# Decoder layer on eight cores: long GpSimd instructions issued as pieces of at most 256 elements a partition

## The chip, the cores and the metric

One Trainium2 chip, all 8 cores, one launch. A core has TensorE (PE), whose weight loads (PEld) overlap its matmuls, VectorE (DVE), ScalarE (ACT), GpSimd (POOL) and SyncE (SP), which here issues the DMAs. They run side by side and wait for each other through semaphores. The time is device microseconds of the slowest core; lower is better. No core speaks to another.

## The reference

Four batches of 256 tokens of width 256 pass one layer. In its core:

```python
x = _layernorm(x + _L0_attn_ref(x, Wq, Wk, Wv, Wg, Ws, Wo, g_norm_weight))   # 16 heads, 64 slots
x = _layernorm(x + _L0_xattn_ref(x, ctx_2048, ...))                          # 8 groups of 2 heads
x = _layernorm(x + _L0_ffn_ref(x, w_gate, w_up, w_down))                     # ternary weights
```

The first attention is a gated linear attention with two passes over 64 memory slots: `p = exp(s - z)` with a running `z = cumlogsumexp(s)`, `softmax(q . sum(k p))`, then that against `sum(p v)`, an RMS norm, a gate `g * sigmoid(g)` and `Wo`. The second has self attention over the 256 tokens and cross attention over 1601 context rows. Its queries, keys and values come from inputs rounded to fp8, `div_clamp_fp8(ln(x), in_scale)`, times weights with a scale; queries and keys are normed over their 128 features, `(q - mean) * rsqrt(var + eps) * w + b`; both results are rounded to fp8 and projected by `wproj`. The feed-forward rotates by a Hadamard matrix and quantises to 8 bits around ternary weights.

## The kernel before, in words

Each pair of cores has one batch, and each core of a pair finishes 128 of its 256 tokens. Where fp32 exactness is wanted a matrix is held as two fp32r parts, `hi` (ScalarE's copy, rounded) and `lo` (what is left, `raw - hi`), and a product is three matmuls (`three`, L135 to L137: hi hi, lo hi, hi lo), or two where one side is exact. Making the `lo` of weights and of the context is GpSimd's work: one `tensor_tensor` subtract for a whole tile.

`attention_abc` runs 4 steps of two head pairs each (i = 0 to 3). GpSimd's list in a step: product `R`; `lo` of the context (1601 elements a partition, steps 0 and 1) or, in step 3, the first group's weights of the second attention; `lo` of the next `w_vg` (2048), of `wo` (1024); the root `rms` (L272, in the last step L299, two halves); `lo` of `w_sqk` (1536).

`attention_two` runs 8 groups (g = 0 to 7; f = g + 1 is the group that is prepared meanwhile). For f: GpSimd scales the raw weights (`scale_group`, L694), ScalarE makes `wb_hi`, GpSimd `wb_lo` (`low_group`, L721) in two parts, "own" (six of eight head blocks, 1536) and "ctx" (512). TensorE projects queries and keys (`inputs`) and the context in four units (`x_projected`); VectorE takes sums of squares (`x_stats`) and mean and variance of `qk_raw` (`inputs_stats`, ending in `qk_mv`, L1178). GpSimd takes roots by a power of -0.5 (`qk_roots`, `x_roots`: `rx`, L885), centres `qk_raw` (L875) and scales it (L880, `qk_normed`), both 768 elements. VectorE scales `kx_raw` by `rx` (L1156), TensorE turns both (L1415 for `kx_raw`), VectorE ends with `qk_lo` (L1186), and the scores of group f may begin. For g: the row maxima, exponentials, TensorE's turning of `probs_self` (L1442) and `probs_cross`, `pT_lo` on VectorE (L1221), the values, and the rounding to fp8 (`round_fp8_halfway` on VectorE with `e_self` L665 and L667, `round_fp8_finish` on GpSimd with `wide_self` L673 and `cat_self` L675). `x_own` (L1239) adds the projection of g - 1 and frees the small PSUM bank in which group 3 also sums three weight sizes (L1539).

The order on each engine is the order of the code: every engine executes its own list, written out by hand, and stands at a wait until its semaphore is reached. So an instruction that is late on VectorE or GpSimd makes all behind it late. Semaphores rise once per tile, after its last instruction.

## Time and profile before

| | before |
|---|---|
| median of 3 runs | 455.56 us (455.24 to 457.16) |
| profiled execution | 455.89 us, slowest core's span 454.1 us (core 2; the others 446.8 to 451.3) |
| TensorE busy | 381.4 us, 84% of the span, mean clock 0.941 |
| VectorE busy | 342.6 us, 75%, 666 instructions |
| ScalarE busy | 253.5 us, 56% |
| GpSimd busy | 234.1 us, 52%, 229 instructions |
| DMA | 31.35 MB, 69 GB/s in the mean |

The first attention takes the first 131 us of core 2, the second until about 427, the feed-forward the rest. The clock is the granted clock of TensorE as a share of full speed: 1.00 is 2.4 GHz, 0.50 is 1.2 GHz. Times in the rows below are microseconds from the span's start, durations beside them; "idle before" is the time an engine stood still just before the instruction, and the arrow names the instruction whose end let it go. A duration is from the start that the profiler notes to the end, so time in which an instruction has started but cannot proceed counts in it.

### The profile page before, as it was taken

Reading aid. Unit: us, or ns where it says so; the run is one execution under the profiler, and the core shown is the slowest. Engines: PE = TensorE matmul, PEld = TensorE weight load, DVE = VectorE, ACT = ScalarE, POOL = GpSimd, SP = SyncE. Lnnn points to the kernel's source line nnn. Section 1 sums busy time; section 2 is a strip of 40 time slices with the busy share of each in tenths; the row PEclk is TensorE's granted clock in tenths of the full one; section 3 lists DMA queues with packets and bytes.
Section 4 is the critical chain, followed back from the end, with each engine's and each line's share of the span. In section 5 each row is a group of like instructions: output and inputs, shape, how many; then the busy total and the mean of one; then the engine's idle time right before and its main releaser. Section 6 shows DMA issues by size and latency. Waiting matters only on the chain. (4 is left out here: it accounts for less than half of the span.)

```text
span 454.1 us, 7204 instructions; the slowest of 8 cores (446.8 to 454.1 us)
## 1 busy us (share of the span) xinstructions
PE 381.4 (84%) x2708; PEld 348.6 (77%) x2708; DVE 342.6 (75%) x666; ACT 253.5 (56%) x451; POOL 234.1 (52%) x229
## 2 busy tenths in 40 slices
PE   2997999997695787779989988989989989978482
PEld 2997888986585776669889877979889879967341
DVE  2366768696758877878988989798988988886544
ACT  3427263625217155847578676577778876665132
POOL 1526758255612378647728637627728633661230
PEclk9999999998779598989999999899999999998877
DMA  8822343010006202005005005001121201001000
GB/s 220 268 71 73 146 158 139 2 48 0 1 3 233 93 0 94 0 2 214 19 1 232 0 1 231 3 1 46 64 124 46 104 14 48 1 0 48 1 0 12
DMA packets 7377, 31.35 MB, mean 69 GB/s; under 512 B 2096, under 2 KB 2224, under 8 KB 5040
## 3 DMA queue, kind: packets, MB, share of 16 engines
q1 hardware_dynamic: 7344, 30.91, 19.1%
q8 instruction: 21, 0.34, 0.3%
q14 instruction: 12, 0.10, 0.1%
HBM read 30.77 MB, written 0.13 MB: 68 GB/s over the span
## 5 line engine op out<-in xcount | busy, mean ns | idle before, releaser
L135 PE MATMUL b_slot<-wb_hi,ctx_features_hi 128*128 128x256 f32 (+1 forms) x208 | 60.6, 291 | 5.2 <-DVE pT_lo L1221 4.1
L136 PE MATMUL b_slot<-wb_lo,ctx_features_hi 128*128 128x256 f32 (+1 forms) x208 | 59.3, 285 | 0.0
L137 PE MATMUL b_slot<-wb_hi,ctx_features_lo 128*128 128x256 f32 (+1 forms) x208 | 58.8, 283 | 0.0
L721 POOL TENSOR_TENSOR wb_lo<-wb_raw,wb_hi 128x1536 fp32r<-128x1536 f32 (+1 forms) x16 | 38.8, 2431 | 13.4 <-ACT wb_hi L715 13.4
L135 PEld LDWEIGHTS b_slot<-wb_hi,ctx_features_hi 128*128 128x128 f32 (+1 forms) x208 | 39.2, 189 | 6.4 <-DVE pT_lo L1221 5.1
L1017 ACT ACTIVATE probs_cross<-b_slot,mxx 128x1024 f32<-128x1024 f32 (+1 forms) x32 | 29.4, 926 | 19.8 <-DVE mxx L1203 19.8
L1199 DVE TENSOR_REDUCE mxp<-b_slot 128x1 f32<-128x1024 f32 (+1 forms) x32 | 30.9, 986 | 12.0 <-PE b_slot L137 12.0
L885 POOL TENSOR_TENSOR rx<-ssq,neg_half 128x8 f32<-128x8 f32 (+1 forms) x16 | 23.4, 1464 | 31.1 <-DVE ssq L1140 31.1
L137 PEld LDWEIGHTS b_slot<-wb_hi,ctx_features_lo 128*128 128x128 f32 (+1 forms) x208 | 39.2, 188 | 0.0
L136 PEld LDWEIGHTS b_slot<-wb_lo,ctx_features_hi 128*128 128x128 f32 (+1 forms) x208 | 39.0, 188 | 0.0
L1221 DVE TENSOR_TENSOR pT_lo<-b_slot,pT_hi 128x1024 fp32r<-128x1024 f32 (+1 forms) x32 | 32.5, 1018 | 7.8 <-ACT pT_hi L1032 7.2
L958 ACT ACTIVATE kx_sq<-b_slot 128x512 f32<-128x512 f32 (+1 forms) x32 | 16.5, 517 | 38.8 <-PE b_slot L137 38.8
L1032 ACT ACTIVATE pT_hi<-b_slot 128x1024 fp32r<-128x1024 f32 (+1 forms) x32 | 27.0, 866 | 14.7 <-PE b_slot L1463 14.7
L135 PE MATMUL b_slot<-pT_hi,vx_hi 128*128 128x256 f32 (+1 forms) x104 | 30.6, 294 | 3.5 <-DVE pT_lo L1221 2.5
L1463 PE MATMUL b_slot<-ident,probs_cross 128*128 128x128 f32 (+1 forms) x208 | 29.5, 291 | 2.2 <-DVE kx_lo L1162 1.2
L135 PE MATMUL b_slot<-kx_hi,qk_hi 128*128 128x512 f32 x64 | 23.9, 373 | 6.2 <-DVE qk_lo L1186 6.0
L136 PE MATMUL b_slot<-pT_lo,vx_hi 128*128 128x256 f32 (+1 forms) x104 | 29.1, 279 | 0.0
L137 PE MATMUL b_slot<-pT_hi,vx_lo 128*128 128x256 f32 (+1 forms) x104 | 29.0, 279 | 0.0
L1156 DVE TENSOR_TENSOR kx_raw<-kx_raw,rx 128x1024 f32<-128x1024 f32 (+2 forms) x24 | 28.0, 1192 | 1.2 <-POOL rx L885 1.1
L1463 PEld LDWEIGHTS b_slot<-ident,probs_cross 128*128 128x128 f32 (+1 forms) x208 | 25.6, 151 | 4.2 <-DVE kx_lo L1162 1.5
L694 POOL TENSOR_SCALAR wb_raw<-wb_raw,head_scale 128x256 f32<-128x256 f32 (+1 forms) x64 | 28.1, 459 | 0.0
L268 POOL TENSOR_TENSOR w_vg_lo<-vg_raw,w_vg_hi 128x2048 fp32r<-128x2048 f32 x4 | 18.2, 4545 | 17.2 <-ACT w_vg_hi L312 17.2
(319 smaller groups left out, 1330.6 us busy)
## 6 DMA issues: line engine op xcount, KB each, us to landing
wb_raw<-dram_w_group SPq DMA_DIRECT2D x8, 1024.0 KB, 7.4
vg_raw<-dram_abc_vg SPq DMA_DIRECT2D x4, 1024.0 KB, 6.9
wp_raw<-dram_w_proj SPq DMA_DIRECT2D x8, 512.0 KB, 3.3
sqk_raw<-dram_abc_sqk SPq DMA_DIRECT2D x3, 768.0 KB, 5.0
wo_raw<-dram_abc_wo SPq DMA_DIRECT2D x4, 512.0 KB, 4.7
ff_raw<-dram_w_gate SPq DMA_DIRECT2D x2, 1024.0 KB, 5.1
ff_raw<-dram_w_up SPq DMA_DIRECT2D x2, 1024.0 KB, 5.1
ff_raw<-dram_w_down SPq DMA_DIRECT2D x2, 1024.0 KB, 5.1
```

The lines of the kernel that those rows point to most:

```text
L135: pe.matmul(out, lh, rh, start=first, stop=False, **kw)
L136: pe.matmul(out, lh, rl, start=False, stop=False, **kw)
L137: return pe.matmul(out, ll, rh, start=False, stop=last, **kw)
L694: last = pool.tensor_scalar(heads, heads, wb["head_scale"][:, kd, j:j + 1], 1.0, ALU.mult, ALU.mult)
L721: pool.tensor_tensor(wb["w"][1][:, :, heads], wb["raw"][g % 2][:, :, heads], wb["w"][0][:, :, heads].bitcast(F32), ALU.subtract).then_inc( ...
L885: pool.tensor_tensor(rx[:, t0:t1], ssq[:, t0:t1], neg_half[:, 0:t1 - t0], ALU.pow).then_inc(s["x_rms"], 1)
L1017: sl.release(act.activation(probs_x[:, n, k0:k1], flat(at("C", g, n, i))[:, 0:k1 - k0], ACT.Exp, bias=mxx[:, n:n + 1], accum_out=smp[:, n, ...
L1032: act.activation(pT[m % 2][0][0:r, 0:n].rearrange("p t n -> p (t n)"), flat(at("T", g, m))[0:r, 0:n * 2 * P], ACT.Copy).then_inc(s["pT_hi" ...
L1156: last = dve.tensor_tensor(kx_raw[0:r, a:a + n], kx_raw[0:r, a:a + n], rx[0:r, a:a + n].unsqueeze(2).broadcast_to([r, n, P]), ALU.mult)
L1199: dve.tensor_reduce(mxp[:, n, i:i + 1], flat(at("C", g, n, i))[:, 0:k1 - k0], AX.X, ALU.max).then_inc(s["max_part"], 1)
L1221: sl.release(dve.tensor_tensor(lo, flat(at("T", g, m))[0:r, 0:n * 2 * P], hi.bitcast(F32), ALU.subtract), "T", g, m)
L1463: last = pe.transpose(ps[0:r, (i * HPG + n) * P:(i * HPG + n + 1) * P], probs_x[:, n, t * P:t * P + r], ident[:])
```

## The change

Eight places on GpSimd that worked on a whole tile in one instruction now work on it in slices of at most 256 elements a partition, with the semaphore on the last. The diff shows `w_sqk`; `w_vg`, the context, `wo` and `wp` use `low_part` in the same way, and `qk_normed` is cut as the centring is. The arithmetic is the same; no instruction of another engine changes, and no DMA.

```diff
+def in_pieces(n, size=256):
+    return [slice(c, min(c + size, n)) for c in range(0, n, size)]
+
+def low_part(pool, low, raw, high):
+    for c in in_pieces(raw.shape[-1]):
+        last = pool.tensor_tensor(low[:, c], raw[:, c], high[:, c].bitcast(F32), ALU.subtract)
+    return last
...
-                pool.tensor_tensor(flat(w_sqk[1]), flat(sqk_raw), flat(w_sqk[0]).bitcast(F32), ALU.subtract).then_inc(s["sqk_split"], 1)
+                low_part(pool, flat(w_sqk[1]), flat(sqk_raw), flat(w_sqk[0])).then_inc(s["sqk_split"], 1)
...
 def low_group(pool, wb, g, part):
...
-    pool.tensor_tensor(wb["w"][1][:, :, heads], wb["raw"][g % 2][:, :, heads], wb["w"][0][:, :, heads].bitcast(F32), ALU.subtract).then_inc(wb["split_" + part], 1)
+    for kd in range(KD):
+        for h in range(heads.start, heads.stop, 2):
+            low, raw, high = (z[:, kd, h:h + 2].rearrange("p h n -> p (h n)") for z in (wb["w"][1], wb["raw"][g % 2], wb["w"][0]))
+            last = pool.tensor_tensor(low, raw, high.bitcast(F32), ALU.subtract)
+    last.then_inc(wb["split_" + part], 1)
...
-                pool.tensor_tensor(qk_raw[:], qk_raw[:], qk_mv[:, :, 0].unsqueeze(2).broadcast_to([P, 6, P]), ALU.subtract).then_inc(s["qk_centred"], 1)
+                for n in range(0, 6, 2):
+                    last = pool.tensor_tensor(qk_raw[:, n:n + 2], qk_raw[:, n:n + 2], qk_mv[:, n:n + 2, 0].unsqueeze(2).broadcast_to([P, 2, P]), ALU.subtract)
+                last.then_inc(s["qk_centred"], 1)
...
```

GpSimd's list in the first attention, from the context split of step 0 to the next split of `w_sqk`. Before:

```order
L281 TENSOR_TENSOR ctx_features_lo<-c_stage,ctx_features_hi 128x1601
L268 TENSOR_TENSOR w_vg_lo<-vg_raw,w_vg_hi 128x2048
L290 TENSOR_TENSOR wo_lo<-wo_raw,wo_hi 128x1024
L272 TENSOR_TENSOR rms<-ss,neg_half 128x8
L264 TENSOR_TENSOR w_sqk_lo<-sqk_raw,w_sqk_hi 128x1536
```

The same place of GpSimd's list now:

```order
L113 TENSOR_TENSOR ctx_features_lo<-c_stage,ctx_features_hi 128x256 x6
L113 TENSOR_TENSOR ctx_features_lo<-c_stage,ctx_features_hi 128x65
L113 TENSOR_TENSOR w_vg_lo<-vg_raw,w_vg_hi 128x256 x8
L113 TENSOR_TENSOR wo_lo<-wo_raw,wo_hi 128x256 x4
L284 TENSOR_TENSOR rms<-ss,neg_half 128x8
L113 TENSOR_TENSOR w_sqk_lo<-sqk_raw,w_sqk_hi 128x256 x6
```

The five tiles stay in their order; the context is seven instructions, `w_vg` eight, `wo` four.

GpSimd's list in group 1 of the second attention, from the "own" weights of group 3 to their "ctx" part. Before:

```order
L721 TENSOR_TENSOR wb_lo<-wb_raw,wb_hi 128x2x768
L673 TENSOR_TENSOR wide_self<-y_self,e_self 128x256
L675 TENSOR_TENSOR cat_self<-wide_self,e_self 128x256
L874 TENSOR_TENSOR qk_rstd<-qk_mv,neg_half 128x6
L875 TENSOR_TENSOR qk_raw<-qk_raw,qk_mv 128x768
L885 TENSOR_TENSOR rx<-ssq,neg_half 128x8
L880 TENSOR_TENSOR qk_raw<-qk_raw,qk_rstd 128x768
L885 TENSOR_TENSOR rx<-ssq,neg_half 128x5
L721 TENSOR_TENSOR wb_lo<-wb_raw,wb_hi 128x2x256
```

The same place of GpSimd's list now:

```order
L736 TENSOR_TENSOR wb_lo<-wb_raw,wb_hi 128x256 x6
L685 TENSOR_TENSOR wide_self<-y_self,e_self 128x256
L687 TENSOR_TENSOR cat_self<-wide_self,e_self 128x256
L890 TENSOR_TENSOR qk_rstd<-qk_mv,neg_half 128x6
L892 TENSOR_TENSOR qk_raw<-qk_raw,qk_mv 128x256 x3
L905 TENSOR_TENSOR rx<-ssq,neg_half 128x8
L899 TENSOR_TENSOR qk_raw<-qk_raw,qk_rstd 128x256 x3
L905 TENSOR_TENSOR rx<-ssq,neg_half 128x5
L736 TENSOR_TENSOR wb_lo<-wb_raw,wb_hi 128x256 x2
```

Between the same short instructions the two weight splits are six and two instructions, the two passes over `qk_raw` three each. L736 is `low_group`'s new line, L892 and L899 those of the two passes.

## Rows read from the trace of the kernel before

The rows are of core 2, the slowest, but for group 5.

**Rows 1.** Windows, columns PE, PEld, DVE, ACT, POOL busy, clock, DMA share, GB/s.

```profile
203.00:236.00 33.00, 30.71 (x239) 28.80 (x238) 29.80 (x63) 23.40 (x46) 19.97 (x21) 1.00 0.21 81
269.00:302.00 33.00, 29.13 (x222) 27.57 (x221) 26.87 (x60) 20.27 (x42) 19.95 (x21) 0.95 0.20 80
```

**Rows 2.** Waits of TensorE: engine, line, releaser, total us, times, longest.

```profile
PE b_slot L135 <- DVE pT_lo L1221: 6.6, 6, 1.8
...
PE b_slot L1442 <- POOL probs_self L921: 1.9, 1, 1.9
...
PE a_slot L135 <- POOL w_vg_lo L268: 1.7, 1, 1.7
```

**Rows 3.** Timeline, TensorE: start, us, instruction, [idle before <-releaser].

```profile
161.44 0.69 PE L1415 MATMUL b_slot<-ident,kx_raw 128*128 128x128 f32 x5 [1.57 <-DVE kx_raw L1156]
...
198.36 0.50 PE L135 MATMUL b_slot<-kx_hi,qk_hi 128*128 128x512 f32 x1 [2.07 <-DVE qk_lo L1186]
...
221.50 0.39 PE L135 MATMUL b_slot<-wb_hi,ctx_features_hi 128*128 128x256 f32 x1 [1.03 <-DVE pT_lo L1221]
...
284.09 0.57 PE L1539 MATMUL b_slot<-wsum,ones 128*128 128x3 f32 x2 [2.53 <-DVE x_own L1239]
```

**Rows 4.** Timeline, VectorE.

```profile
53.01 2.17 DVE L463 TENSOR_TENSOR ok<-ok,mx 128x512 f32<-128x512 f32 x1
...
115.60 3.72 DVE L496 TENSOR_SCALAR ss<-ss 128x4 f32<-128x4 f32 x1
...
148.41 1.67 DVE L673 TENSOR_TENSOR ff_raw<-probs_cross 128x512 f32<-128x512 bf16 x1
...
150.72 1.22 DVE L1156 TENSOR_TENSOR kx_raw<-kx_raw,rx 128x1024 f32<-128x1024 f32 x1
...
157.92 0.17 DVE L1178 TENSOR_SCALAR qk_mv<-qk_mv 128x6 f32<-128x6 f32 x1
...
189.38 1.47 DVE L665 TENSOR_SCALAR e_self<-y_self 128x256 uint16<-128x256 uint16 x1
...
194.56 2.07 DVE L1184 CAST qk_hi<-q_full 128x512 fp32r<-128x512 f32 x1
...
215.00 2.08 DVE L1178 TENSOR_SCALAR qk_mv<-qk_mv 128x6 f32<-128x6 f32 x1
...
223.99 2.48 DVE L1156 TENSOR_TENSOR kx_raw<-kx_raw,rx 128x1024 f32<-128x1024 f32 x1
```

**Rows 5.** Timeline, VectorE of core 3.

```profile
114.09 1.36 DVE L496 TENSOR_SCALAR ss<-ss 128x4 f32<-128x4 f32 x1
```

**Rows 6.** Timeline, GpSimd.

```profile
116.85 2.44 POOL L290 TENSOR_TENSOR wo_lo<-wo_raw,wo_hi 128x1024 fp32r<-128x1024 f32 x1
...
192.83 4.93 POOL L721 TENSOR_TENSOR wb_lo<-wb_raw,wb_hi 128x1536 fp32r<-128x1536 f32 x2
...
213.53 3.52 POOL L721 TENSOR_TENSOR wb_lo<-wb_raw,wb_hi 128x1536 fp32r<-128x1536 f32 x1 [1.60 <-ACT wb_hi L715]
217.81 0.67 POOL L673 TENSOR_TENSOR wide_self<-y_self,e_self 128x256 f32<-128x256 bf16 x1 [0.76 <-DVE e_self L667]
218.56 0.68 POOL L675 TENSOR_TENSOR cat_self<-wide_self,e_self 128x256 fp32r<-128x256 f32 x1
219.19 1.33 POOL L874 TENSOR_TENSOR qk_rstd<-qk_mv,neg_half 128x6 f32<-128x6 f32 x1
220.50 1.47 POOL L875 TENSOR_TENSOR qk_raw<-qk_raw,qk_mv 128x768 f32<-128x768 f32 x1
222.32 1.64 POOL L885 TENSOR_TENSOR rx<-ssq,neg_half 128x8 f32<-128x8 f32 x1 [0.35 <-DVE ssq L1140]
223.92 1.47 POOL L880 TENSOR_TENSOR qk_raw<-qk_raw,qk_rstd 128x768 f32<-128x768 f32 x1
```

**Rows 7.** Groups by form, GpSimd: busy us, mean ns, idle before.

```profile
L268 POOL TENSOR_TENSOR w_vg_lo<-vg_raw,w_vg_hi 128x2048 fp32r<-128x2048 f32 x4 | 18.2, 4545 | 17.2 <-ACT w_vg_hi L312 17.2
...
L919 POOL TENSOR_TENSOR wait_carrier<-sms 128x1 f32<-128x1 f32 x8 | 1.6, 194 | 48.1 <-DVE sms L1194 48.1
```

More of the change, by code:

```diff
@@ L879, in qk_normed @@
                 pool.wait_ge(s["qk_centred"], f + 1)
-                pool.tensor_tensor(qk_raw[:], qk_raw[:], qk_rstd[:].unsqueeze(2).broadcast_to([P, 6, P]), ALU.mult).then_inc(s["qk_normed"], 1)
+                for n in range(0, 6, 2):
+                    last = pool.tensor_tensor(qk_raw[:, n:n + 2], qk_raw[:, n:n + 2], qk_rstd[:, n:n + 2].unsqueeze(2).broadcast_to([P, 2, P]), ALU.mult)
+                last.then_inc(s["qk_normed"], 1)
             def x_roots(f, i):
```

8 lines of the change are left out of this document (4 added, 4 removed).

## The prediction

> **What bounds the kernel now.** I read the idle times of TensorE first. In the steady groups of the second attention the stretch of group 1 (203 to 236 us) has TensorE busy 30.71 of 33 us at clock 1.00, VectorE 29.80, GpSimd only 19.97; group 3's stretch (269 to 302) has 29.13 at clock 0.95 [rows 1]. So little is to be won but TensorE's idle 2.3 us a group, and the waits say whose it is: VectorE's `pT_lo` leads; GpSimd itself is named twice, with `w_vg_lo` (1.7 us) and `probs_self` (1.9) [rows 2]. The gaps that matter here, in order of time, are 1.57 us at 161.44, 2.07 at 198.36, 1.03 at 221.50 and 2.53 at 284.09, each ended by VectorE [rows 3]; the one at 221.50 comes back in groups 2, 4 and 5 with the same length, four in all.
>
> Then VectorE ahead of these gaps. The reader is to see one instruction with two durations. `qk_mv` (L1178, six numbers a partition) takes 0.17 us at 157.92 and 2.08 us at 215.00; `kx_raw` (L1156, 1024) takes 1.22 at 150.72 and 2.48 at 223.99 [rows 4]. Laid beside GpSimd's rows: `wb_lo` runs 213.53 to 217.05, and `qk_mv` ends at 217.08; the scaling of `qk_raw` runs 223.92 to 225.39, and `kx_raw` ends at 226.47, which is 1.08 after it [rows 6]. So a VectorE instruction with its inputs in SBUF stands still while a GpSimd instruction that reads SBUF is under way, until that one's end. I call this the hold. It takes 1.91 us of `qk_mv` and 1.26 of `kx_raw` in a group. VectorE is in order, so `pT_lo` behind `qk_mv` is late by as much, and TensorE's wait of 1.03 us at 221.50 is for `pT_lo`.
>
> By the Trainium skill (SBUF — State Buffer, § SBUF: two separate sides), VectorE and GpSimd share a port pair as an exclusive lock held for the whole instruction, whoever starts first. The trace agrees: 2.08 against 0.17 us [rows 4].
>
> **What a piece costs.** No row shows 256-element pieces in a run. From below: `cat_self` has 256 elements and the next instruction starts 0.63 us after it (218.56 to 219.19 [rows 6]). Eight of these are 5.04 us against 4.55 for the whole 2048 of `w_vg_lo` [rows 7]: 0.07 us for each added piece. From above: an instruction with one element takes 0.19 us [rows 7], and all of it might be added for each. I take 0.07, since that row has a piece's own size. Then 1536 elements (3.52 us [rows 6]) become 6 x 0.63 = 3.8, so +0.3; 2048 +0.5; 1024 (2.44 [rows 6]) +0.1; 768 in queries (1.47 [rows 6]) 3 x 0.63 = 1.9, so +0.4. The added pieces are 28 for `w_vg`, 15 `w_sqk`, 12 context, 12 `wo`, 48 `wb_lo`, 32 queries, 24 `wp`: 171. GpSimd gains 12 us of work (33 at 0.19); it has 13 free in each group of 33.
>
> The Trainium skill (GPSIMD Engine Reference, § 7) speaks against the change: many small reads cost about 102 cycles each, which do not overlap. As an estimate from that page, at 1.2 GHz and two reads a piece, that is 0.17 us a piece and 29 us for 171; no run here shows it yet, and the sum does not use it.
>
> **Does VectorE get in between two pieces?** This decides the gain. For it: at 194.56 `qk_hi` was held with two back-to-back `wb_lo` behind and before it (192.83, 4.93 us together) and ended at 196.63, before the second was done; the hold was let go at the boundary [rows 4, 6]. On core 3 the little `ss` at 114.09 waited 1.36 us, one boundary [rows 5]. Against it: on the profiled core the same `ss` at 115.60 took 3.72 us, past the boundary at 116.85 and through the whole of `wo_lo`, which ended at 119.29 [rows 4, 6]. I count the boundary as usually open. A hold by pieces is then 0 to 0.6 us, 0.3 in the mean.
>
> **The terms, by stage.**
> First attention, step 0. TensorE waits 1.67 us for `w_vg_lo` once [rows 2], which runs behind the context's split; both are cut: +0.5 (six added pieces at 0.07) and +0.5. So TensorE resumes 1.0 later. Behind it, `ok` at 53.01 (2.17 us, 512 elements [rows 4]) was held by `w_sqk_lo` and is less so now, and half comes back; steps 1 and 2 lose some 0.4 through `rms`, queued on GpSimd behind 18 pieces. Together +0.9 (end at 0.19 a piece: +3.5).
> End of first attention: `ss` at 115.60 gains up to 3, but `rms` (L299) stands behind `wb_lo` and `wo_lo` on GpSimd, which ended only at 119.29 [rows 6] and get 0.4 longer. 0 (from -0.9, as core 3's row would have it, to +1.0).
> Set-up of the second attention and group 0. The gap at 161.44 is for a `kx_raw` that is held by the centring of queries; a third of it is left to wait for: -1.0. One VectorE instruction of the input rounding (148.41, 1.67 us, 512 elements [rows 4]) is held by a 512-element `wb_lo`, now two pieces: -0.5, half of the hold. `probs_self`, which TensorE awaits (1.9 us [rows 2]), stands behind `wb_lo`: +0.3. At 189.38 `e_self` takes 1.47 and at 194.56 `qk_hi` 2.07, both ahead of the gap of 2.07 [rows 3, 4]; more than 2 us of the two are holds, but the queries' two passes before it are +0.9 and hold back ScalarE's copies: -1.0. Together -2.2 (-4 to -0.5).
> Groups 1, 2, 4, 5. `qk_mv` is held 0.3 instead of 1.91, so `pT_lo` is 1.6 early and the gap of 1.03 closes. What is late next is GpSimd's row: `wb_lo` +0.3 and some 0.2 for VectorE's instructions that now come between, but the wait of 0.76 before `wide_self` goes; centring +0.4, and the 0.35 before `rx` goes [rows 6]. So `rx` ends at about 223.9 as before; `kx_raw` is held one piece, 0.5 instead of 1.26, and ends at 225.7, where it was 226.47. TensorE, 1.03 early, wants it at about the same time. The scaling of queries now has `kx_raw` between its pieces and ends 1.5 later, still ahead of its transposes. The rest of the chain to `qk_lo` moves unchanged. 4 x -1.0 = -4.1 (at 0.19 a piece `kx_raw` is 0.6 later, and it is 4 x -0.4).
> Group 3. The gap of 2.53 is for `x_own` (L1239), four short instructions behind `qk_mv`: -1.7. After it the clock fell: 0.95 over group 3's stretch against 1.00 in group 1, where the gap was 1.03 [rows 1, 3]; that is 5% of 33 = 1.6 us, and a gap of 0.9 should keep the clock, with some doubt: -3.0 (-1.5 to -3.5).
> Groups 6, 7 and the feed-forward: 0; no split stands ahead of a wait there.
>
> Sum: +0.9 + 0 - 2.2 - 4.1 - 3.0 = -8.4. The profiled execution took 455.9 us (span 454.1 and 1.8 around it), 0.3 above the median of 455.56; so 447.5.
>
> **Rivals.**
> A. Boundary closed: VectorE loses each boundary to the next piece, as `ss` did on core 2. Where a run of pieces stands, the hold is as long as before plus the run's added time. Then `qk_mv` is late 0.3 more, five groups +0.4 each = 2; first attention +1.9 as nothing comes back; set-up +1.2: +5, about 460.5. It decides from the point where the stall of `qk_mv` stays near 2 us. Against it: core 3's row and `qk_hi`.
> B. Dear pieces: boundaries open, but 0.19 or more a piece. GpSimd, not VectorE, then sets `kx_raw`. +3.5 + 1.0 - 0.5 - 1.6 - 1.5 = +0.9 with all far ends together, 456.5; with half of them 452. For it: GpSimd's row from `wb_lo` to `rx` has only 1.1 us of waits in it [rows 6]. Against it: `cat_self`'s spacing. It decides from 0.12 a piece.
> C. More than forecast: the start's loss is won back (0), set-up and group 3 at their good ends: 0 - 4 - 4.1 - 3.5 = -11.6, and with core 3's 0.9 at the end of the first attention -12.5: 443. Against it: each end was set by GpSimd's own order.
> D. The holds are hidden anyway: VectorE is free earlier but TensorE waits for ScalarE's drains of x instead. ScalarE is busy 23.40 of 33 [rows 1]; this would leave half of the groups' 4.1 and some 1 less in group 3: -5.3, 450.5. Against it: the gaps' rows name VectorE.
>
> **How the numbers follow.** Forecast 0.50 (444 to 451.5 by itself), C 0.10, D 0.12, B 0.15, A 0.13. Faster by over 0.5% is below 453.3: forecast, C, D and a third of B = 0.77, less 0.03 for the forecast's own tail: 0.74. Within 0.5% (what a measurement of this kernel can barely tell): 0.12. Slower, above 457.8: A and 0.01 of B, 0.14. The range leaves out A and the far end of C: 443 to 456.5.
>
> **What would show it.** Right: `qk_mv` under 0.8 us and `kx_raw` under 1.9 in every group, pieces 0.6 to 0.7 apart, no gap at `pT_lo`, group 3's clock near 1.00, TensorE's wait for `w_vg_lo` 0.5 to 1.5 longer. Wrong: `qk_mv` still near 2 us (A); pieces 0.75 apart and TensorE's second wait on `kx_raw` longer than 1 (B); TensorE's gap at 221.50 now named ScalarE (D).

## The result and the profile after

The changed kernel takes 457.12 us (median of 20 runs, 454.5 to 458.1), the kernel before 455.34 us beside it (20 runs). The ratio is 1.0045 (95% interval 1.0029 to 1.0061): 1.8 us slower, just inside the 0.5% that was called no change, and outside the range of 443.0 to 456.5. Forecast was 447.5 us, faster.

The page of the changed kernel, busy time of each engine and, below it, TensorE's granted clock in 40 slices of the span:

```profile
PE 381.4 (84%) x2708; PEld 347.5 (77%) x2708; DVE 332.7 (73%) x666; ACT 253.1 (56%) x451; POOL 268.4 (59%) x400
...
PEclk9999899999969679599999999999999999999877
```

TensorE's busy time is the same to 0.1 us, and its clock is 9 tenths or more in the four slices (24 to 27) where group 3 lies. VectorE is busy 9.9 us less (342.6 before; on the other cores 0.7 to 9.7 less). GpSimd has 171 instructions more and is busy 34.3 us more (234.1 before). VectorE is not TensorE, so its 9.9 us are a gain only where TensorE waits for it.

The stretches of groups 1 and 3 with a margin ahead of them, as in [rows 1], columns PE, PEld, DVE, ACT, POOL, clock, DMA share, GB/s, core 2 of the changed kernel:

```profile
207.00:240.00 33.00, 31.03 (x241) 29.14 (x239) 28.97 (x64) 23.67 (x47) 22.82 (x34) 1.00 0.22 81
274.00:307.00 33.00, 30.47 (x238) 28.57 (x237) 28.02 (x64) 23.26 (x44) 23.08 (x34) 1.00 0.20 81
```

Group 3's clock is 1.00 where it was 0.95. GpSimd has gone from 20.0 to 22.8 us of 33.

TensorE's waits, as in [rows 2] (total us, times, longest):

```profile
PE b_slot L147 <- DVE pT_lo L1241: 5.8, 7, 1.4
PE a_slot L588 <- DVE og L514: 5.2, 1, 5.2
PE a_slot L147 <- POOL w_vg_lo L113: 4.9, 2, 3.5
...
PE b_slot L1462 <- POOL probs_self L941: 3.6, 1, 3.6
...
PE b_slot L154 <- ACT y_self L1045: 1.5, 5, 0.3
...
PE b_slot L1559 <- DVE x_own L1259: 1.3, 1, 1.3
```

The two waits that name GpSimd have grown, `w_vg_lo` from 1.7 us once to 4.9 in two, `probs_self` from 1.9 to 3.6. A wait of 0.3 that was not in the profile before stands in five groups, where the projection now waits for ScalarE's `y_self` copy. `x_own` has fallen from 2.5 to 1.3. Behind the first of the two waits for `w_vg_lo` the clock fell, which it had not done before (below).

**Where the time is, by stage.** Two marks can be read in every trace: the first matmul of the second attention, and the first of the scores of each group (`b_slot<-kx_hi,qk_hi`). The table has the median over the eight cores of the profiled execution, for every kernel of this study; a group's period is from its scores to the next group's, as the difference of these medians. These are medians of cores in one execution; the timed medians are of the slowest core, and go by themselves. For kernels whose first attention is the one before, the first column still runs from 128.0 to 129.3, so that column tells 1.3 us at best.

| kernel | second attention starts | from there to scores of group 1 | group 1 | group 2 | group 3 | group 4 | end | timed |
|---|---|---|---|---|---|---|---|---|
| before | 128.0 | 67.0 | 33.2 | 32.9 | 36.9 | 33.0 | 449.4 | |
| changed | 135.1 | 66.5 | 32.7 | 32.7 | 33.3 | 32.7 | 451.0 | 457.1 |
| e1_first | 134.3 | 67.1 | 33.2 | 33.0 | 37.2 | 32.9 | 455.9 | 461.5 |
| e4_second | 130.5 | 66.5 | 32.7 | 32.8 | 33.3 | 32.6 | 447.4 | 451.3 |
| e2_weights | 130.7 | 68.2 | 33.5 | 33.4 | 33.9 | 33.5 | 451.8 | 457.4 |
| e3_queries | 129.3 | 66.4 | 34.1 | 32.4 | 34.9 | 32.5 | 448.0 | 450.3 |
| e5_512 | 130.9 | 68.5 | 32.6 | 32.7 | 34.0 | 32.7 | 449.7 | 455.8 |
| e6_128 | 143.8 | 67.7 | 34.6 | 34.9 | 34.4 | 34.4 | 469.5 | 476.9 |
| e7_path | 131.2 | 65.7 | 32.7 | 32.8 | 33.3 | 32.7 | 447.1 | 452.6 |
| e9_group3 | 128.9 | 66.0 | 33.9 | 32.4 | 34.9 | 32.4 | 447.5 | 450.2 |
| e10_price | 134.5 | 69.0 | 33.6 | 34.8 | 38.5 | 33.4 | 463.6 | 469.7 |
| e11_order | 129.1 | 66.3 | 33.9 | 32.4 | 34.3 | 32.4 | 446.6 | 450.5 |
| e12_two | 128.4 | 67.0 | 32.2 | 32.4 | 33.8 | 32.3 | 444.2 | 451.9 |
| e13_both | 128.9 | 66.2 | 34.3 | 32.4 | 32.4 | 32.5 | 444.5 | 448.8 |
| e14_two_order | 128.5 | 67.0 | 32.3 | 32.3 | 32.4 | 32.3 | 443.9 | 449.9 |

The names: e1_first has the pieces in the first attention alone, e4_second in the second alone, e2_weights and e3_queries in one kind of the second's instructions each; e5_512 and e6_128 have other sizes; e7_path has two splits whole, e10_price the price and no pieces; e9_group3, e11_order, e12_two, e13_both and e14_two_order build on e3_queries.

The changed kernel starts its second attention 7.1 us late, and wins 5.5 us from there to the end, 3.6 of them in group 3. The other groups give 0.2 to 0.5 each, not 1.0. Group 3's clock fell on all eight cores before (core 2's stood at 0.95 in the mean of its stretch, [rows 1]) and falls on none now. (The kernel before was timed again with each set of runs: 455.3, 454.4, 455.1, 454.1 and 455.2 us.)

**What a piece costs.** GpSimd in the first attention, core 2 of the changed kernel:

```profile
41.46 5.52 POOL L113 TENSOR_TENSOR w_vg_lo<-vg_raw,w_vg_hi 128x256 fp32r<-128x256 f32 x8
```

Eight pieces take 5.52 us where the whole took 4.55 [rows 7]: 0.97 / 7 = 0.14 us for each added piece. The forecast had 0.07. Over 171 pieces that is 24 us of the 34.3 that GpSimd is busy longer.

And TensorE behind it (start, us, instruction, [idle before <-releaser]):

```profile
47.03 0.65 PE L147 MATMUL a_slot<-w_vg_hi,xT_hi 128*128 128x512 f32 x1 [3.51 <-POOL w_vg_lo L113]
...
74.79 0.50 PE L147 MATMUL a_slot<-w_vg_hi,xT_hi 128*128 128x512 f32 x1 [1.41 <-POOL w_vg_lo L113]
...
126.72 0.66 PE L588 MATMUL a_slot<-ident,og 128*128 128x128 f32 x2 [5.15 <-DVE og L514]
...
181.64 0.66 PE L1462 MATMUL b_slot<-ident,probs_self 128*128 128x128 f32 x2 [3.58 <-POOL probs_self L941]
...
225.91 0.39 PE L147 MATMUL b_slot<-wb_hi,ctx_features_hi 128*128 128x256 f32 x1 [0.65 <-DVE pT_lo L1241]
...
287.22 0.38 PE L1559 MATMUL b_slot<-wsum,ones 128*128 128x3 f32 x2 [1.27 <-DVE x_own L1259]
```

The first wait grew by 1.84 us, and the context's and `w_vg`'s splits ahead of it have 6 + 7 = 13 added pieces: 13 x 0.14 = 1.82. The second was 0.48 before, and then for `og`.

The first wait costs more than its length. Windows of core 2, the kernel before and then two of the changed kernel (columns as above):

```profile
47.00:49.00 2.00, 2.00 (x12) 1.68 (x11) 0.58 (x1) 0.07 (x1) 2.00 (x2) 1.00 0.00 0
```

```profile
47.00:49.00 2.00, 1.97 (x5) 1.58 (x6) 0.36 (x1) 0.00 (x0) 2.00 (x4) 0.56 0.01 4
49.00:51.00 2.00, 2.00 (x6) 1.54 (x6) 0.00 (x0) 0.00 (x0) 2.00 (x3) 0.59 0.00 0
```

Behind the wait of 3.51 us the clock stood at its lower level, 1.2 GHz, for most of these 4 us, and the twelve matmuls on `w_vg` took 4.44 us (47.03 to 51.47) instead of 2.86 (45.87 to 48.73): another 1.6 us. The clock fell there on all eight cores, and on none of the kernel before, where the wait is 1.67 us. In group 1 of the second attention the gap at `pT_lo` shrank from 1.03 to 0.65 (0.42 in groups 2, 4 and 5, about 0.42 in most groups of the other cores) and did not close [rows 3].

**What a shorter instruction gives back.** VectorE in group 1, core 2 of the changed kernel, from the statistics of the queries on:

```profile
219.51 0.51 DVE L1198 TENSOR_SCALAR qk_mv<-qk_mv 128x6 f32<-128x6 f32 x1
219.93 0.83 DVE L675 TENSOR_SCALAR y_self<-y_self 128x256 bf16<-128x256 bf16 x1
220.79 0.66 DVE L677 TENSOR_SCALAR e_self<-y_self 128x256 uint16<-128x256 uint16 x1
221.48 0.67 DVE L679 TENSOR_SCALAR e_self<-e_self 128x256 bf16<-128x256 bf16 x1
222.07 0.47 DVE L1259 SCALAR_TENSOR_TENSOR x_own<-b_slot,pscale,x_own 128x256 f32<-128x256 f32 x1
...
228.81 1.63 DVE L1176 TENSOR_TENSOR kx_raw<-kx_raw,rx 128x1024 f32<-128x1024 f32 x1 [0.43 <-POOL rx L905]
```

And the same stretch before:

```profile
216.99 0.21 DVE L663 TENSOR_SCALAR y_self<-y_self 128x256 bf16<-128x256 bf16 x1
217.24 0.23 DVE L665 TENSOR_SCALAR e_self<-y_self 128x256 uint16<-128x256 uint16 x1
217.50 0.23 DVE L667 TENSOR_SCALAR e_self<-e_self 128x256 bf16<-128x256 bf16 x1
217.65 0.48 DVE L1239 SCALAR_TENSOR_TENSOR x_own<-b_slot,pscale,x_own 128x256 f32<-128x256 f32 x1
```

`qk_mv` does get in: 0.51 us where it took 2.08 [rows 4]. But the split is still under way behind it, and the three short instructions that follow are each held by a piece of their own: 0.62, 0.43 and 0.44 us more than before. Of 1.57 us won, 1.49 are given back here. This group shows the hold at its worst: `y_self` is held so in 3 of the 40 cases (groups 1 to 5 of eight cores), and in the other 37 it takes 0.21 us. The two `e_self` are held in all 40 (0.64 to 0.67 us each, 0.23 before). So as a rule 0.85 of some 1.57 us are given back, and the gap at `pT_lo` goes from 1.03 to 0.42 and not to nothing. `kx_raw` takes 1.63 instead of 2.48, but now starts after an idle 0.43 us, waiting for GpSimd.

GpSimd pays at the same places (core 2, the changed kernel; the split of the group's own weights, the centring, the root, the scaling):

```profile
218.55 4.21 POOL L736 TENSOR_TENSOR wb_lo<-wb_raw,wb_hi 128x256 fp32r<-128x256 f32 x6 [1.60 <-ACT wb_hi L727]
...
225.43 1.75 POOL L892 TENSOR_TENSOR qk_raw<-qk_raw,qk_mv 128x256 f32<-128x256 f32 x3
227.15 1.63 POOL L905 TENSOR_TENSOR rx<-ssq,neg_half 128x8 f32<-128x8 f32 x1
228.75 2.73 POOL L899 TENSOR_TENSOR qk_raw<-qk_raw,qk_rstd 128x256 f32<-128x256 f32 x3
```

The scaling took 1.47 us whole [rows 6]; in three pieces it takes 2.73, of which 0.28 are the price, and most of the rest is `kx_raw` running from 228.8 to 230.4 between its first piece and its second. Count for each instruction what it took beyond the shortest of its line, tiles and shape, where that is over 0.05 us (so the price of a piece is not in it): VectorE's excess on core 2 fell from 35.4 to 24.3 us and GpSimd's rose from 5.7 to 16.8, 11.1 us on either side. Core 2 is the best case for VectorE. Over the eight cores its excess changed by -11.1 to +0.8 us, -7 in the median, and GpSimd's rose by 11 to 12 on every one.

By the Trainium skill (SBUF — State Buffer, § SBUF: two separate sides), the shared port pair goes to whoever starts first, for its whole instruction. The trace agrees in both directions: `kx_raw`, 1.63 us, now stands in the scaling's way, 2.73 us for three pieces.

### The profile page after: what moved, and what is told of

Same layout as the page of the kernel before. It is cut to its first block and busy times, and to the rows that moved or that the text cites. A ratio compares the mean times of both kernels' runs of the same rounds, so it can differ in the third digit from the quotient of the medians.

```text
span 452.7 us, 7375 instructions; the slowest of 8 cores (448.6 to 452.7 us)
## 1 busy us (share of the span) xinstructions
PE 381.4 (84%) x2708; PEld 347.5 (77%) x2708; DVE 332.7 (73%) x666; ACT 253.1 (56%) x451; POOL 268.4 (59%) x400
## 5 line engine op out<-in xcount | busy, mean ns | idle before, releaser
L736 POOL TENSOR_TENSOR wb_lo<-wb_raw,wb_hi 128x256 fp32r<-128x256 f32 x64 | 48.0, 784 | 12.4 <-ACT wb_hi L727 12.4
L1241 DVE TENSOR_TENSOR pT_lo<-b_slot,pT_hi 128x1024 fp32r<-128x1024 f32 (+1 forms) x32 | 32.4, 1016 | 6.8 <-ACT pT_hi L1052 6.1
L978 ACT ACTIVATE kx_sq<-b_slot 128x512 f32<-128x512 f32 (+1 forms) x32 | 16.5, 515 | 32.3 <-PE b_slot L149 32.2
L113 POOL TENSOR_TENSOR w_vg_lo<-vg_raw,w_vg_hi 128x256 fp32r<-128x256 f32 x32 | 22.1, 729 | 17.1 <-ACT w_vg_hi L324 17.1
L905 POOL TENSOR_TENSOR rx<-ssq,neg_half 128x8 f32<-128x8 f32 (+1 forms) x16 | 22.4, 1401 | 12.6 <-DVE ssq L1160 12.6
L1483 PE MATMUL b_slot<-ident,probs_cross 128*128 128x128 f32 (+1 forms) x208 | 26.6, 273 | 0.9 <-ACT probs_cross L1037 0.5
L939 POOL TENSOR_TENSOR wait_carrier<-sms 128x1 f32<-128x1 f32 x8 | 1.6, 194 | 41.9 <-DVE sms L1214 41.9
L113 POOL TENSOR_TENSOR wp_lo<-wp_raw,wp_hi 128x256 fp32r<-128x256 f32 x32 | 22.4, 732 | 4.5 <-ACT wp_hi L1059 4.5
```

Of the source, the lines that this page charges most:

```text
L113: last = pool.tensor_tensor(low[:, c], raw[:, c], high[:, c].bitcast(F32), ALU.subtract)
L736: last = pool.tensor_tensor(low, raw, high.bitcast(F32), ALU.subtract)
L905: pool.tensor_tensor(rx[:, t0:t1], ssq[:, t0:t1], neg_half[:, 0:t1 - t0], ALU.pow).then_inc(s["x_rms"], 1)
L1241: sl.release(dve.tensor_tensor(lo, flat(at("T", g, m))[0:r, 0:n * 2 * P], hi.bitcast(F32), ALU.subtract), "T", g, m)
L1483: last = pe.transpose(ps[0:r, (i * HPG + n) * P:(i * HPG + n + 1) * P], probs_x[:, n, t * P:t * P + r], ident[:])
```

## The experiments

Theory 1: the loss is GpSimd's own time, 0.14 us a piece, on the path context, `w_vg`, TensorE in the first attention; the gain is in the second. The low clock behind the first wait, 1.6 us, belongs to that path, though the theory as it was written did not have it. The rival: the late start is made up anyway, and the pieces of the second attention gain nothing. The diffs are against the changed kernel unless said otherwise.

### Pieces in the first attention alone

`low_group`, `wp`, centring and scaling are whole again:

```diff
-                low_part(pool, flat(wp[1]), flat(wp_raw), flat(wp[0])).then_inc(s["wp_split"], 1)
+                pool.tensor_tensor(flat(wp[1]), flat(wp_raw), flat(wp[0]).bitcast(F32), ALU.subtract).then_inc(s["wp_split"], 1)
...
```

> The changed kernel with pieces in the first attention alone (w_sqk, w_vg, context, wo); the splits of the group's weights, of wp, the centring and the scaling of queries are whole again. Theory 1 (the pieces of the first attention cost GpSimd about 0.14 us each on a path that TensorE waits for, and nothing there gives it back; the second attention gains): the second attention starts 5 to 7 us later than in the kernel before, group 3 has its long period of 36.9 us again, and the time is 460 to 462 us. Rival (the late start is made up while the second attention is set up, and the pieces of the second attention gain nothing): the time is 456 to 458 us, that of the changed kernel.

461.52 us, ratio 1.0139 (1.0107 to 1.0171). The second attention starts 6.3 us late, group 3 has its long period of 37.2, and the clock falls behind the wait for `w_vg_lo` on all eight cores as in the changed kernel. Theory 1 holds, with its number.

### Pieces in the second attention alone

```diff
-                low_part(pool, flat(w_vg[1]), flat(vg_raw), flat(w_vg[0])).then_inc(s["vg_split"], 1)
+                pool.tensor_tensor(flat(w_vg[1]), flat(vg_raw), flat(w_vg[0]).bitcast(F32), ALU.subtract).then_inc(s["vg_split"], 1)
...
```

and `w_sqk`, the context and `wo` in the same way.

> The changed kernel with the first attention's four splits whole again; pieces only in the group's weights, wp, centring and scaling. Theory 1: the second attention starts where it did before (mark near 128 us), keeps the changed kernel's periods (32.7 us a group, 33.3 us in group 3), and the time is 449 to 451 us, faster than before by 4 to 6 us. Rival: within 1 us of the kernel before, 455 us.

451.27 us, ratio 0.9929 (0.9906 to 0.9953), 0.3 above the expected range; the periods are those of the changed kernel to 0.1 us. The rival is out. The second attention starts at 130.5 and not near 128, 1.2 to 2.5 us later than in kernels with everything whole up to there (128.0 to 129.3): the first group's weights are split at the end of the first attention, and these pieces are still there.

### Which pieces of the second attention

One kernel keeps only the weights' pieces (`low_group`, `wp`), the other only the queries':

```diff
-                for n in range(0, 6, 2):
-                    last = pool.tensor_tensor(qk_raw[:, n:n + 2], qk_raw[:, n:n + 2], qk_mv[:, n:n + 2, 0].unsqueeze(2).broadcast_to([P, 2, P]), ALU.subtract)
-                last.then_inc(s["qk_centred"], 1)
+                pool.tensor_tensor(qk_raw[:], qk_raw[:], qk_mv[:, :, 0].unsqueeze(2).broadcast_to([P, 6, P]), ALU.subtract).then_inc(s["qk_centred"], 1)
```

> Pieces only in the splits of the group's weights and of wp. If the gain of the second attention comes from the weights' splits (the hold of the statistics of queries and of wide instructions behind the 2048-element split), the time is that of the second-attention kernel, 449 to 451 us, and group 3's period 33.3 us. If the queries' centring and scaling, which VectorE's copies meet in every group, bring it, group 3 stays at 36 to 37 us and the time is 454 to 456 us.

457.42 us, ratio 1.0071 (1.0047 to 1.0094).

> Pieces only in the centring and scaling of queries. The opposite of the kernel with the weights' splits alone: 454 to 456 us with group 3 at 36 to 37 us if the weights' splits bring the gain; 449 to 451 us with group 3 at 33.3 us if the centring and scaling do. If the two kernels with one part each both lie halfway, each part takes its own share.

450.25 us, ratio 0.9910 (0.9879 to 0.9941).

Neither pair of expectations fits as a whole: the queries' time is the one expected if their pieces bring the gain, but their group 3 is 34.9 and not 33.3, and the weights' kernel has group 3 short and is slower even so. The weights' pieces, on which the forecast put most of its gain, make the kernel slower when alone: they bring group 3 down by 3.0 us, but every other group is 0.3 to 0.5 us longer, and 3.9 us are lost up to group 1's scores. The queries' pieces, from which the forecast had only the shorter hold of `kx_raw`, win 0.5 us in groups 2 and 4 and 2.0 in group 3, and lose 0.9 in group 1 alone, where the clock falls (below). The rows above suggest the reason: one long VectorE instruction (`kx_raw`, 1.22 us) stands behind the queries' pieces and goes in between them once, so it is held once, for 0.41 instead of 1.26 (1.63 us with the queries' pieces, 2.48 with the weights' alone); behind the weights' pieces stand several short ones that are held one after the other, as a rule `qk_mv` for 0.33 us and the two `e_self` for 0.85. There are also 4 added pieces for the queries in a group, and 9 for the weights (5 + 1, and 3 for `wp`).

### Larger and smaller pieces

```diff
-def in_pieces(n, size=256):
+def in_pieces(n, size=512):
```

with steps of four heads in `low_group` and of three in the queries' passes; and the same with 128, one head and one.

> The changed kernel with pieces of at most 512 elements (queries in two pieces of 384, the group's own weights in four pieces of 512 and 256). Theory 1 (a fixed price of about 0.14 us for each piece added on GpSimd's path, and holds that grow with the length of the piece): the splits of w_vg and context together are 4 instead of 8 pieces and 4 instead of 7, so the first attention's loss of about 5 us falls to some 2 us, the second attention keeps its gain, and the time is 451 to 454 us. Rival (the first attention loses because TensorE's input waits on VectorE's entry between pieces, whatever their number): 456 to 458 us, as with 256.

455.77 us, ratio 1.0016 (0.9995 to 1.0038): missed, 1.8 above the range. The first attention is as theory 1 has it (130.9 instead of 135.1). Group 3 is not: the wait for `x_own` is 2.36 to 2.58 us again, and its period 34.0 to 34.2 us on three cores and 35.5 to 35.9 on the five where the clock fell. That is 0.7 us against the changed kernel; 2.0 more are lost between the start of the second attention and the scores of group 1 (68.5 against 66.5), a stretch that theory 1 had nothing for. So both ways of the trade are in this run, fewer pieces and longer holds, but its larger loss is not taken apart.

> The changed kernel with pieces of at most 128 elements. Theory 1: every split has twice as many pieces, the price of 0.14 us a piece doubles the loss in the first attention (second attention starts 6 to 8 us after the changed kernel's) and adds 1 us a group through GpSimd: 468 to 478 us. Rival (shorter pieces mean shorter holds, which pay for it): 455 to 462 us.

476.93 us, ratio 1.0488 (1.0459 to 1.0516). Theory 1, at the upper end; both its terms came out larger than said, the start 8.7 us after the changed kernel's (6 to 8 expected) and groups 1.1 to 2.2 longer (1 expected). GpSimd in the first attention, core 2 of this kernel:

```profile
72.25 6.66 POOL L113 TENSOR_TENSOR w_vg_lo<-vg_raw,w_vg_hi 128x128 fp32r<-128x128 f32 x16
```

6.66 us for 16 pieces against 5.52 for 8: 0.14 us for each added piece, the same as from 1 to 8. So the price is per instruction at both sizes.

### Only the two splits on the path made whole

`w_vg` and the context whole, all else in pieces.

```diff
-                    low_part(pool, c[1][:, i], c_stage[:], c[0][:, i]).then_inc(s["c_split"], 1)
+                    pool.tensor_tensor(c[1][:, i], c_stage[:], c[0][:, i].bitcast(F32), ALU.subtract).then_inc(s["c_split"], 1)
...
```

> The changed kernel with w_vg's and the context's splits whole; all else in pieces (w_sqk, wo, group's weights, wp, queries). These two splits stand back to back before TensorE's projection of values and gates. Theory 1 (the path of GpSimd to TensorE is context and w_vg alone; pieces of w_sqk and wo lie beside other work): TensorE's wait for w_vg_lo falls from 3.5 to 1.7 us and the second one, 1.4 us, goes; the second attention starts 3 to 4 us earlier than in the changed kernel; time 452.5 to 454 us. Rival (every added piece counts, whichever split it belongs to): about half of the first attention's loss stays, 454.5 to 456 us.

452.62 us, ratio 0.9948 (0.9926 to 0.9969). TensorE's waits, core 0:

```profile
45.72 0.50 PE L147 MATMUL a_slot<-w_vg_hi,xT_hi 128*128 128x512 f32 x1 [1.67 <-POOL w_vg_lo L280]
```

1.67 us again, no wait for `w_vg_lo` where the second one was, and the clock does not fall there on any core. Theory 1 with its numbers. Of the 7.1 us of the first attention, 3.9 are these two splits (1.6 of them the clock), about 2 the first group's weights (above), and what is left, about 1, is `w_sqk`, `wo` and the scatter of that column.

### The price without the pieces

The kernel before, with small instructions ahead of every split instead of pieces:

```diff
+def delay(pool, const, count):
+    for _ in range(count):
+        n = next(const["column"])
+        pool.tensor_tensor(const["scrap"][:, n:n + 1], const["neg_half"][:, 0:1], const["neg_half"][:, 0:1], ALU.mult)
...
+                delay(pool, const, 5)
                 pool.tensor_tensor(flat(w_vg[1]), flat(vg_raw), flat(w_vg[0]).bitcast(F32), ALU.subtract).then_inc(s["vg_split"], 1)
```

> The kernel before, every split, centring and scaling whole, with small GpSimd instructions ahead of each (one element a partition, 0.19 us each in the rows of the kernel before), as many as come nearest to the price of the pieces added there at 0.14 us a piece: 5 ahead of w_vg, 4 ahead of w_sqk, of a context part and of the group's own weights, 2 ahead of wo and wp, 1 ahead of the keys' weights, of the centring and of the scaling. Theory 1 (the loss is GpSimd's time alone, the gain is what shorter instructions give VectorE): the second attention starts 5 to 7 us later than before, as in the changed kernel, nothing is given back in group 3, and each group is at least as long as before: 461 to 467 us. Rival (the loss comes from TensorE or VectorE being disturbed by the pieces themselves, not from their added time on GpSimd): 455 to 457 us.

469.68 us, ratio 1.0354 (1.0317 to 1.0390), 2.7 us above the range. Its page has GpSimd busy

```profile
PE 391.6 (83%) x2708; PEld 356.5 (76%) x2708; DVE 343.3 (73%) x666; ACT 254.7 (54%) x451; POOL 255.4 (54%) x349
```

21.3 us more than before, against 171 x 0.14 = 24 of pure price in the changed kernel. TensorE, core 5:

```profile
46.71 0.50 PE L142 MATMUL a_slot<-w_vg_hi,xT_hi 128*128 128x512 f32 x1 [2.97 <-POOL w_vg_lo L277]
...
73.94 0.50 PE L142 MATMUL a_slot<-w_vg_hi,xT_hi 128*128 128x512 f32 x1 [0.82 <-POOL w_vg_lo L277]
```

This is the run that tells most. In the first attention it is as late as the changed kernel (134.5 against 135.1), and on six of eight cores the clock falls behind the wait of 2.97 us too: there the price, with the clock that it costs, is all, and shorter instructions give next to nothing back. From there to the end it is 7.7 us longer than before, and 13.2 us longer than the changed kernel. So, taking this kernel as the price alone, the changed kernel is a price of about 16 us (469.7 - 454.1 = 15.6 timed) and a gain of about 14 (15.6 - 1.8) that nearly cancel. It is a stand-in: its small instructions stand ahead of each whole one and so move the whole hold, where pieces spread their price through it, and the clock's share is in the 16 as well.

### Pieces in one group

With the queries' pieces everywhere, the group's own weights in pieces only in group 3, whose period is the long one:

```diff
                 if g and f + 1 < GROUPS:
-                    low_group(pool, wb, f + 1, "own")
+                    low_group(pool, wb, f + 1, "own", cut=g == 3)
```

> The kernel before with the queries' centring and scaling in pieces, and the 1536-element split of the group's weights in pieces in group 3 alone. Theory 1 (the weights' split pays only where its hold on the statistics of the queries makes TensorE idle so long that its clock falls, which is in group 3; elsewhere its pieces cost): group 3's period falls from 34 to 36 us to 33 us, all others stay at 32.4 us, and the time is 448 to 450 us, 1 to 2 us below the kernel with the queries' pieces alone. Rival (the pieces of one group bring nothing, the clock falls there anyway): 450.3 us.

450.22 us, ratio 0.9904 (0.9873 to 0.9935): the rival's number. VectorE on core 2 of this kernel, ahead of TensorE's wait:

```profile
273.40 0.69 DVE L1201 TENSOR_SCALAR qk_mv<-qk_mv 128x6 f32<-128x6 f32 x1
274.00 0.82 DVE L675 TENSOR_SCALAR y_self<-y_self 128x256 bf16<-128x256 bf16 x1
274.86 0.65 DVE L677 TENSOR_SCALAR e_self<-y_self 128x256 uint16<-128x256 uint16 x1
275.54 0.65 DVE L679 TENSOR_SCALAR e_self<-e_self 128x256 bf16<-128x256 bf16 x1
276.12 0.47 DVE L1262 SCALAR_TENSOR_TENSOR x_own<-b_slot,pscale,x_own 128x256 f32<-128x256 f32 x1
```

From the start of `qk_mv` to that of `x_own` are 2.72 us, and before 217.65 - 215.00 = 2.65 in group 1. The hold is cut and paid out again in four parts. So it is on five cores; on the other three (0, 5 and 6) `y_self` takes 0.21 us, and `x_own` comes 0.6 us earlier. TensorE's wait for `x_own` was 2.60 us on this core and 1.97 on core 0. The windows behind it, core 2:

```profile
276.00:278.00 2.00, 1.36 (x11) 1.36 (x12) 2.00 (x5) 0.00 (x0) 1.75 (x4) 0.92 0.00 0
278.00:280.00 2.00, 2.00 (x11) 2.00 (x11) 1.76 (x6) 1.86 (x2) 2.00 (x3) 0.50 0.05 12
280.00:282.00 2.00, 2.00 (x15) 2.00 (x14) 0.42 (x1) 0.11 (x1) 0.71 (x2) 0.73 0.00 0
```

and core 0:

```profile
277.00:279.00 2.00, 1.90 (x17) 1.90 (x18) 1.93 (x6) 0.55 (x1) 1.92 (x4) 1.00 0.03 4
279.00:281.00 2.00, 2.00 (x20) 2.00 (x19) 1.70 (x4) 1.42 (x2) 2.00 (x3) 1.00 0.03 8
```

On core 2 the clock falls to 0.50 (1.2 GHz) and the group takes 35.5 us, on core 0 it stays at 1.00 and the group takes 33.3. These two cores differ in the wait too. Cores with the same wait set the clock apart: with 1.97 us core 0 takes 33.3 and core 5, whose clock fell, 34.9; with 2.6 us core 3, whose clock stayed at 1.00, takes 34.0 and core 2 35.5. So 1.5 to 1.6 us of group 3's length is the clock, 0.6 to 0.7 the longer wait, and the wait for `x_own` is what goes ahead of the fall.

### Two long pieces

With the queries' pieces, the 1536 elements in two of 768:

```diff
-    pool.tensor_tensor(wb["w"][1][:, :, heads], wb["raw"][g % 2][:, :, heads], wb["w"][0][:, :, heads].bitcast(F32), ALU.subtract).then_inc(wb["split_" + part], 1)
+    cuts = [slice(kd, kd + 1) for kd in range(KD)] if part == "own" else [slice(0, KD)]
+    for k in cuts:
+        last = pool.tensor_tensor(wb["w"][1][:, k, heads], wb["raw"][g % 2][:, k, heads], wb["w"][0][:, k, heads].bitcast(F32), ALU.subtract)
+    last.then_inc(wb["split_" + part], 1)
```

> The kernel with only the queries' centring and scaling in pieces, and the 1536-element split of the group's own weights in two pieces of 768. If a hold ends at the next boundary of pieces and each later instruction of VectorE is held again: the statistics' last instruction (qk_mv) is held 0.2 to 0.5 us instead of 1.9, and y_self behind it is held by the second piece 1.2 us or more, so that the sum of the two stays near 1.9 us, and the time within 1 us of the kernel with the queries' pieces alone, 450.3 us. If the hold simply goes: no hold on y_self over 0.3 us, and a time of 448 to 449 us, group 3 below 34 us.

451.87 us, ratio 0.9948 (0.9925 to 0.9971). VectorE in group 4, core 5:

```profile
313.46 0.42 DVE L1197 TENSOR_SCALAR qk_mv<-qk_mv 128x6 f32<-128x6 f32 x1
313.80 0.21 DVE L675 TENSOR_SCALAR y_self<-y_self 128x256 bf16<-128x256 bf16 x1
314.04 1.76 DVE L677 TENSOR_SCALAR e_self<-y_self 128x256 uint16<-128x256 uint16 x1
```

The hold moved as a whole: 0.25 on `qk_mv` and 1.53 on `e_self` (0.23 free), 1.78 together, against 1.91 before. It was expected on `y_self` and came one instruction later, in 38 of 40 groups; in the other two `y_self` took 1.91 and 1.95. This shows the redistribution by itself: the gap at `pT_lo` is 1.03 again in groups 1, 2, 4 and 5. The time is 1.6 us above the kernel with the queries' pieces alone, more than the 1 us expected, with intervals that overlap; its profiled cores are earlier (444.2 against 448.0), so from these runs the two can't be ranked.

### The order of VectorE in group 3, and both

If a chain of held instructions is the trouble, what TensorE waits for must stand ahead of them. With the queries' pieces only, in group 3 `x_own` goes ahead of `y_self`:

```diff
+                if g == FF_SUMMED:
+                    output_added(g - 1)
                 sl.wait_out(dve, "OS", g)
                 round_fp8_halfway(dve, ys[:], es[:], s["rounded_s"], 5 * g)
...
-                if g:
+                if g and g != FF_SUMMED:
                     output_added(g - 1)
```

> The kernel with only the queries' centring and scaling in pieces, and in group 3 VectorE updates x_own ahead of y_self instead of behind it. Theory 1 (group 3 is longer than the others because TensorE stands idle for x_own until its clock falls; the wait is VectorE's queue ahead of x_own): TensorE's wait of 2.5 us falls to under 1 us, the clock of that stretch stays at 1.00, group 3's period falls from 33.8 to 35.4 us to about 32.7 us on every core, and the time is 447.5 to 449.5 us. Rival (the wait ends on something else, or y_self, now later, costs as much): 450 us.

450.53 us, ratio 0.9913 (0.9879 to 0.9946): missed. The wait is 1.81 to 1.87 us on all eight cores, and VectorE shows why (core 1):

```profile
276.94 2.06 DVE L1194 TENSOR_SCALAR qk_mv<-qk_mv 128x6 f32<-128x6 f32 x1
278.92 0.47 DVE L1255 SCALAR_TENSOR_TENSOR x_own<-b_slot,pscale,x_own 128x256 f32<-128x256 f32 x1
```

The whole split's hold on `qk_mv` still stands ahead. The group takes 34.7 to 34.8 us on six cores, on which the clock fell, and 33.2 on two, on which it stayed. Neither edit helps alone; each leaves the other's hold. Both together, once with six pieces in group 3 only, once with the two long pieces:

> Two edits at once in group 3, on top of the queries' centring and scaling in pieces everywhere: the 1536-element split of the group's own weights is in six pieces there, and VectorE updates x_own ahead of y_self. Each edit alone left TensorE's wait for x_own at 1.8 us or more, since with the one x_own stood behind y_self's three held instructions and with the other behind qk_mv's hold of 1.9 us. Theory 1: with both the wait is under 1 us on every core, the clock of that stretch stays at 1.00, group 3's period is 32.6 to 33.2 us on all cores (33.4 to 35.6 with one edit), and the time 447.5 to 449.5 us. Rival (another wait takes the place, or y_self behind x_own costs as much in TensorE's next step): 450 us.

448.82 us, ratio 0.9886 (0.9846 to 0.9926). VectorE, core 2:

```profile
277.17 0.69 DVE L1201 TENSOR_SCALAR qk_mv<-qk_mv 128x6 f32<-128x6 f32 x1
277.76 0.47 DVE L1262 SCALAR_TENSOR_TENSOR x_own<-b_slot,pscale,x_own 128x256 f32<-128x256 f32 x1
278.16 0.43 DVE L675 TENSOR_SCALAR y_self<-y_self 128x256 bf16<-128x256 bf16 x1
278.63 0.66 DVE L677 TENSOR_SCALAR e_self<-y_self 128x256 uint16<-128x256 uint16 x1
```

and TensorE there:

```profile
278.29 0.38 PE L1564 MATMUL b_slot<-wsum,ones 128*128 128x3 f32 x2 [0.47 <-DVE x_own L1262]
```

The wait is 0.47 to 0.50 us on all eight cores, no core's clock falls in group 3, and its period is 32.3 to 32.5 us on every one, that of its neighbours. Theory 1's numbers, with a period 0.2 us shorter than the shortest expected.

> The kernel with the group's own weights split in two pieces of 768 and the queries' work in pieces, and in group 3 x_own ahead of y_self: in it the hold of 1.5 us that had moved to e_self stands behind x_own. Theory 1: TensorE's wait for x_own falls from 2.35 us to under 1 us, group 3's period from 33.8 to 32.4 to 33.0 us, the time falls by 1 us or more against the kernel with two pieces, to 449.5 to 451 us. Rival: no change, 451.9 us.

449.90 us, ratio 0.9899 (0.9872 to 0.9927); the wait is 0.19 to 0.21 us and group 3 takes 32.4. As theory 1 had it.

The kernel with both edits beats the kernel before by 1.1% and the changed kernel by 8.3 us (457.12 - 448.82, from two sets of runs; by the ratios to the kernel before, 1.6%). The intervals of the six kernels with the queries' pieces and the rest whole or nearly so (448.8 to 451.9) overlap: that the queries' pieces win 4 us is measured; the 1.4 us from there to the best of them show in group 3's period, and not by the timing alone.

## Why the prediction was wrong, step by step

Two steps carry most of the miss: the term of the first attention, +0.9 against 7.1 measured, and in the groups the step from the hold of `qk_mv` to `pT_lo`, -4.1 against -1.2.

- **The price of a piece, 0.07 us: mis-sized, the step that failed first.** It measured 0.14, at two sizes. The row chosen was `cat_self` of 256 elements, 0.63 us to the next start; but the split's own pieces stand 0.69 to 0.70 apart. The whole split of 2048 takes 0.57 for each 256, so these 0.07 us of spacing are the difference between a price of 0.06 and one of 0.13. The value lies between the two stated bounds, 0.07 and 0.19, and not at the row nearest in size. By the Trainium skill (GPSIMD Engine Reference, § 7. Performance pitfalls for Q7 kernels) a small read costs about 102 cycles that do not overlap, from which the estimate was 0.17 us a piece. The measurement, 0.14, lies nearer to that than to 0.07.
- **Start of the first attention, +0.9: mis-sized.** The first wait for `w_vg_lo` grew by 1.84 (1.0 was forecast), a second one of 1.41 appeared where the forecast had 0.4 through `rms`. The context is split in steps 0 and 1; the forecast counted its pieces on the path in step 0 alone. And it put the clock at nothing here: behind the longer wait it fell on every core, 1.6 us more. The price alone does not make the 7.1: with the forecast's own ends (+0.9 at 0.07 us, +3.5 at 0.19) a price of 0.14 gives, as an estimate, some 2.4 at the start, and 0.6 by the end's far value of +1.0. The path as such was right: with these two splits whole, 3.9 us return.
- **End of the first attention, 0: wrong.** The wait for `og` went from 3.65 to 5.15 on core 2, and keeping only the first group's weights in pieces costs 1.2 to 2.5 us. `rms` behind them was named, and costed at 0.4 set against an equal gain.
- **Boundaries open: right for nearly all holds, and not what decided.** `qk_mv` fell to 0.51 and `kx_raw` to 1.63, within the marks set (under 0.8 and 1.9). It was closed for `ss` in the first attention: at 74.87 it took 2.67 us, through three pieces, and so on all eight cores (2.67 to 2.70); near 44 us it took 4.7 to 4.8 on three cores. Behind the one at 74.87 TensorE waits 0.74 us for VectorE's `SM`, a wait that was not there before.
- **Groups 1, 2, 4 and 5, -1.03 each: the mechanism was incomplete.** The step "`qk_mv` is held 0.3 instead of 1.91, so `pT_lo` is 1.6 early" failed. It left out that the two `e_self`, and at times `y_self`, behind `qk_mv` meet the same split and are each held by a piece: 0.85 of the 1.57 us are given back as a rule, 1.49 at worst. Measured: -0.5, -0.2, -0.3 and -0.2. The two long pieces show it cleanly: 1.78 of the 1.91 us are paid after all, 1.53 of them on `e_self`.
- **Group 3, -3.0: right, -3.6,** clock included: 1.00 instead of 0.95. The wait for `x_own` fell to 1.27 (0.9 was expected). The way was given in part: `x_own` comes 0.7 us earlier in the group, not 1.7, and TensorE arrives 0.56 later. With the same pieces in group 3 alone TensorE arrives as before and the wait is 1.97 to 2.60. So that it fell far enough to keep the clock is partly luck.
- **Set-up and group 0, -2.2: mis-sized,** -0.5. The gap at 161.44 went on core 2 (on six others 0.4 to 1.3 us of it stayed), and the one of 2.07 at 198.36 went; `probs_self` took 1.7 of it back (+0.3 was forecast), and over group 0 the clock stood lower (0.88 in the mean of the stretch against 0.94, median over the cores).
- **The rivals.** B (dear pieces, from 0.12 us) is nearest to what happened, with a price of 0.14 that it said decides. Its far end, 456.5, is 0.6 us under the measured time, but by terms that miss both ways: it has the first attention at +4.5 (7.1 measured) and group 3 at -1.5 (-3.6). A's time was further off; its mechanism occurred for `ss` and not for `qk_mv`, on which it rests. D's remark that something else waits next was true in a small way: the 0.3 us for ScalarE's `y_self` in five groups.

Put together: forecast -8.4, measured +1.6 in the cores' medians. Of the 10 us between, 6.2 are the first attention, 1.7 set-up and group 0, 2.9 groups 1, 2, 4 and 5, less 0.6 in group 3 and 0.2 behind the groups. The timed difference is +1.8; the sum of the forecast was laid on the profiled 455.9 and not on the median, which moves it by 0.3.
